# Feed-forward down projection: one wait for the inner values' low parts, or one for each part

### Which function is being tuned?

```python
h = _layernorm(x) * (1 + ca) + sa
x = x + ga * mamba(h)              # selective scan, 1024 channels, 16 states
h = _layernorm(x) * (1 + cb) + sb
gate = fp4_linear(h, w_gate)       # x and w quantised in blocks of 16
y = fp4_linear(h, w_up)            # 512 -> 1408
h = silu(gate) * y
x = x + gb * fp4_linear(h, w_down) # 1408 -> 512
```

### Which lines change?

`down` waits for `h_lo` in the loop over the 11 blocks, at blocks 0, 4 and 8, each time for the group that starts there, where it waited once, ahead of the first product, for all three groups. The wait for `out_ready` comes first in both. No instruction of arithmetic is added or taken away, and no other engine's program changes. `end_down`, the down products of the last tile, is as before.

```diff
                     def down(t):
-                        wait(pe, S["h_lo"], t.at(3, 3))
                         wait(pe, S["out_ready"], t.at(1))
                         for k in range(FT):
+                            for i, (a, _) in enumerate(TURNS):
+                                if k == a:
+                                    wait(pe, S["h_lo"], t.at(3, i + 1))
                             if closes(t.shift(1)) and k == FT - 5:
                                 end_turn(1)
                             op = three(down_ps[:, :], [h[:, k, :] for h in hh], [v[:, k, :] for v in w2], k == 0, k == FT - 1)
```

### Where does the old version spend its time?

How to read it: one execution, slowest core, us unless ns; L and a number is a source line. 1 busy time by engine, 2 the same in 40 slices (tenths; PEclk the granted TensorE clock), 3 DMA queues, 4 the chain that set the end, 5 groups by cost and what they waited for, 6 DMA issues and landing times. The chain is left out here.

```text
span 5161.3 us, 67236 instructions
## 1 busy us (share of the span) xinstructions
PE 4767.4 (92%) x21964; PEld 3287.6 (64%) x21964; DVE 4794.1 (93%) x5476; ACT 3336.1 (65%) x7037; POOL 3831.4 (74%) x1722
## 2 busy tenths in 40 slices
PE   8799899998999999989899999968999999999999
PEld 3555555555555555555555555555888888888888
DVE  8999999999999999999999999997888888888887
ACT  3777877777777777787777877765444444444442
POOL 6999999999999999999999999994223222322221
PEclk9899999999999999999999999978999999999999
DMA  7555565555656656556556665553000110011000
GB/s 258 180 194 194 190 203 187 195 194 192 201 188 198 195 189 197 191 192 200 189 193 192 197 200 187 188 172 138 31 31 31 33 35 31 31 34 34 31 31 29
DMA packets 402675, 745.79 MB, mean 144 GB/s; under 512 B 44083, under 2 KB 44211, under 8 KB 402198
## 3 DMA queue, kind: packets, MB, share of 16 engines
q1 hardware_dynamic: 401590, 738.08, 43.8%
q0 software_dynamic: 736, 3.41, 0.2%
HBM read 698.05 MB, written 43.26 MB: 144 GB/s over the span
## 5 line engine op out<-in xcount | busy, mean ns | idle before, releaser
L712 POOL TENSOR_TENSOR slot<-du,b_row 128x1024 f32<-128x1024 f32 x1024 | 2394.5, 2371 | 2.9 <-DMA b_row<-b_c_rows 2.9
L1045 DVE TENSOR_TENSOR_SCAN decays<-decays,state,slot 128x512 f32<-128x512 f32 x1376 | 1687.1, 1271 | 61.2 <-POOL slot L712 54.8
L912 ACT ACTIVATE decays<-delta,rate 128x512 f32<-128x512 f32 x2048 | 1385.1, 687 | 49.1 <-DVE slot L993 0.7
L1106 PE MATMUL work_ps<-h_t,win 128*128 128x512 f32 x2048 | 978.4, 625 | 138.5 <-ACT delta L848 109.8
L1183 PEld LDWEIGHTS y_ps<-ident,slot 128*128 128x128 f32 x8192 | 946.5, 143 | 237.3 <-issue 177.8
L1183 PE MATMUL y_ps<-ident,slot 128*128 128x128 f32 x8192 | 1021.3, 277 | 41.7 <-POOL slot L719 29.1
L1568 POOL TENSOR_TENSOR hq<-hid,qinv 128x1408 f32<-128x1408 f32 x63 | 163.4, 2594 | 1018.5 <-DVE qinv L1594 1018.5
L1052 DVE TENSOR_TENSOR slot<-decays,c_row 128x512 f32<-128x512 f32 x1376 | 871.4, 674 | 3.3 <-DMA c_row<-b_c_rows 3.3
L719 POOL TENSOR_TENSOR slot<-slot,c_row 128x1024 f32<-128x1024 f32 x336 | 795.2, 2367 | 82.3 <-ACT state L901 80.2
L1045 DVE TENSOR_TENSOR_SCAN slot<-decays,state,slot 128x512 f32<-128x512 f32 x672 | 819.2, 1263 | 4.2 <-POOL slot L712 2.2
L1106 PEld LDWEIGHTS work_ps<-h_t,win 128*128 128x128 f32 x2048 | 392.7, 200 | 589.3 <-issue 491.8
(11 more groups left out here) (274 smaller groups left out, 7359.3 us busy)
## 6 DMA issues: line engine op xcount, KB each, us to landing
b_row<-b_c_rows SPq DMA_DIRECT2D x1024, 256.0 KB, 3.9
c_row<-b_c_rows SPq DMA_DIRECT2D x1024, 256.0 KB, 3.8
win<-in_w_in SPq DMA_DIRECT2D x256, 256.0 KB, 4.4
xt<-in_x SPq DMA_DIRECT2D x16, 1024.0 KB, 6.7
xr<-in_x SPq DMA_DIRECT2D x64, 256.0 KB, 4.3
x_after_mamba<-xr SPq DMA_DIRECT2D x64, 256.0 KB, 4.6
xa<-x_after_mamba SPq DMA_DIRECT2D x64, 256.0 KB, 3.0
xres<-x_after_mamba SPq DMA_DIRECT2D x64, 256.0 KB, 2.7
```

The lines of the kernel that those rows point to most:

```text
L712: pool.tensor_tensor(slot[:, u % SLOTS, :, :], du[:, p % 2, :, :], two(b_row[:, u % BC_RING, :]), ALU.mult).then_inc(S["ub_ready"], 1)
L912: act.activation(decay[u % 2][:, i, :], delta[:, p % 2, i, :], ACT.Exp, scale=rate[:, 2 * p + i, n:n + 1]).then_inc(S["decay_ready"], 1)
L1045: dve.tensor_tensor_scan(d if u in DVE_C else h, d, h, state[:, 2 * p + i, n:n + 1], ALU.mult, ALU.add).then_inc(S["scan_done"], 1)
L1106: op = pe.matmul(dst[:, :], win[:, i % WIN_RING, k, :], h_t[:, k, :], start=(k == 0), stop=(k == KT - 1))
```

### How fast was the old version?

| | before |
|---|---|
| time, median of 3 runs | 5159.74 us (5157.7 to 5160.44) |
| profiled execution, its own time | 5163.48 us |
| its span | 5161.3 us |
| TensorE matmul busy | 4767.4 us, 92% |
| VectorE busy | 4794.1 us, 93% |
| ScalarE busy | 3336.1 us, 65% |
| GpSimd busy | 3831.4 us, 74% |
| mean granted TensorE clock | 0.975 |

### What was expected?

The prediction took TensorE and VectorE to wait for each other in turn, leaving VectorE's own loop of about 24.38 us as the bound; 5159.7 - 11.3 = 5148.4 us, between 5144 and 5157.

### Did it help?

Change in run time: -0.31%.

| | before | after |
|---|---|---|
| time, median of 7 runs | 5159.74 us (5157.7 to 5160.97) | 5143.23 us (5142.11 to 5144.67) |
| ratio, with 95% interval | | 0.9969 (0.9959 to 0.998) |
| profiled execution, own time / span | 5163.48 / 5161.3 us | 5143.44 / 5141.3 us |
| TensorE, VectorE busy | 92%, 93% | 92%, 93% |
| transposes of a tile's input, turn 1 to the last | 3617.61 to 5115.65: 1498.04 us | 3614.26 to 5095.55: 1481.29 us |

The change takes 16.5 us off, 0.3%. The spans of the two profiled executions lie 20.0 us apart, and the last row says where: 16.75 us of that fall between the second turn of the feed-forward loop and the last one that transposes an input (61 turns). Another 3.35 us were there at its start (3617.61 against 3614.26), before any instruction that the change touches; the profiled execution of before was above the range of its seven timed runs.

What follows compares the result with a forecast made beforehand.

Steps and rivals of the forecast that it cites:

- TensorE's 16.4 us of stops: Feed-forward part: TensorE waits ahead of the down products for VectorE's low parts in 35 turns, 16.4 us in all.
- VectorE's 11.8 us: Feed-forward part: VectorE waits in 29 turns for the next input's high part; these 11.8 us were to go as well.
- the wait at the first block: Down products, block 0: its low part should be ready, the first subtraction being done about 1.15 us before the third.
- the later two: Down products, blocks 4 and 8: these come far later than the low parts they wait for.
- The stop inside the products or lower clock: Down products: 0.3 us lost in each of 62 turns against 0.1 gained, about 5172 us; slower by over 0.2%: 0.05.
- the term for VectorE's own loop: Feed-forward turn: 24.57 us less 11.8/62 is about 24.38 us, including the 2.7 us wait for GpSimd.
- these 11.8 us less 0.5: Whole kernel: about 11.8 us won, less a little for the start and the end; 11.3 us taken off.
- 24.31 us for TensorE's loop: Feed-forward turn: 24.57 us less TensorE's own waits, 16.4/62, is about 24.31 us.
- 1.15 us of lead: Three low-part subtractions, 1.75 us together: the first is done about 1.15 us ahead of the third.
- stops no more: Feed-forward loop: TensorE no longer stops, gets some tenths of a us ahead of VectorE and transposes the next input earlier.

### Why was the prediction right in its mechanism and wrong in its size?

The prediction was 5148.4 us, between 5144 and 5157, with faster by over 0.2% the likeliest. The kernel took 5143.23 us, 0.8 us below the range; 16.5 us were won where 11.3 were forecast.

**The main cause of the 16.5 us.** Before, the feed-forward loop was held by a ring through two engines, a chain of waits that comes back to where it began, one lap in two turns: third low part of the inner values on VectorE, start of the down products on TensorE, 23.9 us later the transposes of the next input, 1.26 us later the low part of that input on VectorE, 22.15 us later the low parts of the inner values again. With the 1.8 us from the start of the low parts to the start of the down products that is 49.1 us for two turns, and longer and shorter turns, about 24.8 and 24.3 us, alternated. The change lets the down products start once the first low part is done; they then follow the transposes of the next input by 0.38 us and hold nothing up, and all but a few turns take 24.27 us, which is VectorE's own loop. From the transposes of the second turn to the last ones the traces show 1498.04 us before and 1481.29 after, 16.75 us less. That it was the ring, and not the wait as such, was shown by keeping the wait for all three parts and taking the next input's low part at a later point of VectorE's loop, with an unused addition of the same size in its old place: 5144.2 us against 5159.6. Releasing the down products at the second part, 0.37 us earlier than at the third, gave 5147.3 us: the ring shrank by that, so a turn by half of it, from 24.56 to 24.37 us.

**What was right.** That the two engines wait for each other in turn, that TensorE's 16.4 us of stops and VectorE's 11.8 us are one matter, that the wait at the first block is met and the later two cost nothing, and that VectorE's own loop is what is left after the change. The ring over two turns was not in the prediction; it was found from the traces afterwards. The wait for GpSimd stayed as it was, 168 us. The stop inside the products or lower clock that was named as the way to a slower kernel did not come: from the first down product to the next input's transposes TensorE took 23.9 us before and after, and the granted clock was 1.00 in 3640 to 5000 us in both.

**The step that failed** is the term for VectorE's own loop. The prediction said: 24.57 us a turn, less 11.8 us of waits over 62 turns, is 24.38 us, and the forecast gain was these 11.8 us less 0.5. The loop is 24.27 us. The 11.8 us were taken from a row of idle time, and idle time is counted from the end of one instruction to the start of the next, while the recorded times of VectorE's instructions overlap when nothing holds them. These two lines of the timeline after show it: the product is 0.54 us long, but the next instruction starts 0.46 us after it began.

```profile
4392.08 0.54 DVE L1639 TENSOR_TENSOR hid<-act_gate,up_ps 128x384 f32<-128x384 f32 x1
...
4392.54 0.69 DVE L1660 TENSOR_TENSOR hx_lo<-turn_ps,hx_hi 128x512 fp32r<-128x512 f32 x1
```

That 0.46 us is VectorE's own pace is seen where an unused addition, which waits for no other engine, stood in the second instruction's place: it followed the product by 0.46 to 0.48 us. The same pair in two successive turns before the change:

```profile
4403.86 0.54 DVE L1639 TENSOR_TENSOR hid<-act_gate,up_ps 128x384 f32<-128x384 f32 x1
...
4404.78 0.69 DVE L1660 TENSOR_TENSOR hx_lo<-turn_ps,hx_hi 128x512 fp32r<-128x512 f32 x1 [0.38 <-ACT hx_hi L1494]
...
4428.59 0.54 DVE L1639 TENSOR_TENSOR hid<-act_gate,up_ps 128x384 f32<-128x384 f32 x1
...
4429.13 0.69 DVE L1660 TENSOR_TENSOR hx_lo<-turn_ps,hx_hi 128x512 fp32r<-128x512 f32 x1
```

In the first it stands 0.92 us apart, a stall of 0.46 us of which the row counts 0.38. In the second it stands 0.54 us apart, a stall of 0.08 us of which no row says anything. Over the 62 turns before the change the distances exceed 0.46 us by 16.7 us in all, where the row of waits has 11.8. After the change they exceed it by 0.8 us, 0.5 of that in the last of them. So this one pair of instructions gave back 15.9 us, which is nearly all of the 16.75 us that the loop gained. The Trainium skill, page "Perfetto Trace Analysis", section "Optimizing Scalar/DVE Operations", says that the profiled latency of a DVE (VectorE) instruction holds about twice its data-access overhead, "since the write-acknowledgement half overlaps with the next instruction". The trace agrees in that the recorded end of one instruction is later than the start of the next, here by 0.08 us.

The same subtraction gave 24.31 us for TensorE's loop, and that was too long as well: with VectorE's loop made shorter, TensorE took 24.22 us a turn. The forecast did not rest on this term.

**A condition that was missed, without cost.** The prediction gave the first part 1.15 us of lead and took the wait at the first block to be met for that reason. It is always met, because the transposes of the next input, ahead of it, already wait for the same part: they overwrite the PSUM tile that it is made from. After the change they start 0.82 to 0.84 us after the low parts begin, in every turn but the last. So TensorE does still stop, against the prediction's "stops no more", but there and briefly: by the 24.22 us above, about 0.05 us a turn.

**A coincidence that the prediction did not see.** After the change VectorE takes the next input's low part 0.03 us after ScalarE's copy of its high part ends, in all 62 turns, just as it did before, where it had to wait for that copy. The way from the first low part through TensorE's transposes and the copy is as long as VectorE's own, to 0.01 us. No run separates the two in the changed kernel, so a shorter loop of VectorE alone need not make it faster.

### What carries over to other kernels?

When two engines wait for each other in alternate turns, follow the starts around the whole ring, even over more than one turn: the period is the ring's length divided by its turns, and releasing one link earlier gains its advance divided by the same number, until an engine's own loop is longer. Size an engine's own loop from the start-to-start distances of a turn in which nothing waited, or take for each pair of instructions the smallest distance over many turns; do not subtract the rows of idle time from the period. The ring could be cut at either of two points here, and the second cut was then worth nothing: with VectorE's low part of the input moved and no addition in its place the kernel took 5137.2 us, and with the change on top of that 5137.3.

### What did the runs show of the hardware that I had not expected?

- Waits that no row shows, of up to 0.08 us: a VectorE instruction of 128x384 elements is recorded as 0.54 us long, but the next one starts 0.46 us after it when free.
- The three waits inside and ahead of the run of down products cost nothing that the trace shows once they are met: TensorE's matmuls were busy in 799.81 of 800 us from 4000 to 4800 us after the change, against 795.56 before.
- The start of the feed-forward loop moved by up to 5 us between profiled executions (transposes of turn 1 at 3612.34 to 3617.61 us over six kernels) with no relation to the edits (3612.34 and 3616.36 us in the two kernels without the addition), so spans of single profiled executions do not price a change of this size; the stretch between two fixed instructions inside the loop does.
